# A new order of steps on all four engines from the second batch norm on, and three groups of 8 warming matmuls in place of one of 12

**Profiler page.** One profiled execution on the slowest core, in us unless ns is written; L12 is line 12 of the kernel. 1 busy time (PEld: TensorE's weight loads), 2 busy tenths in 40 slices (PEclk: granted clock), 3 DMA queues, 4 the chain that ended last, 5 costly groups with the idle time before them and its releaser, 6 DMA issues.

```text
span 276.0 us, 5046 instructions; the slowest of 8 cores (271.8 to 276.0 us)
## 1 busy us (share of the span) xinstructions
PE 249.3 (90%) x1664; PEld 148.7 (54%) x1664; DVE 237.1 (86%) x625; ACT 198.9 (72%) x355; POOL 61.6 (22%) x97
## 2 busy tenths in 40 slices
...
GB/s 153 304 311 330 325 326 277 175 4 0 1 0 2 0 1 2 0 1 2 0 2 0 0 2 0 4 232 33 205 123 144 238 29 263 5 262 212 124 224 30
...
## 3 DMA queue, kind: packets, MB, share of 16 engines
...
## 4 chain that ended last, share of the span: by engine, by line
PE 60%; ACT 13%; DVE 12%; issue 7%; DMA 6%; POOL 1%; DVEq 0%; SPq 0%; ACTq 0%
PE psX L1639 10%; PE psW L1428 7%; PE psA L1428 7%; PE psX L1428 7%; PE psF L1428 6%; ACT arena L914 6%; DMA arena<-in_x_dram 3%; ACT arena L861 3%; DMA arena<-token_weights 2%; PE psA L1614 2%; PE psX L1614 2%; PE psA L1616 2%; PE psA L1615 2%; PE psX L1616 2%; PE psX L1615 2%
## 5 line engine op out<-in xcount | busy, mean ns | idle before, releaser
L1639 PE MATMUL psX<-arena,w2f 128*128 128x392 f32 x92 | 36.5, 495 | 0.6 <-DVE arena L1365 0.6
L1365 DVE TENSOR_TENSOR arena<-arena 128x392 f32<-128x392 f32 x64 | 35.3, 576 | 1.3 <-DMA arena<-token_weights 0.7
L1428 PE MATMUL psA<-arena 128*128 128x392 f16 (+2 forms) x144 | 26.4, 340 | 2.8 <-DVE arena L1063 2.2
L914 ACT ACTIVATE arena<-arena,bh 128x1568 f32<-128x1568 f32 x16 | 24.5, 1593 | 1.6 <-DVE arena L544 1.6
L1428 PE MATMUL psX<-arena 128*128 128x392 f16 (+2 forms) x144 | 24.8, 325 | 0.0
L1428 PE MATMUL psW<-arena 128*128 128x392 f16 (+2 forms) x144 | 24.7, 325 | 0.1
L1428 PE MATMUL psF<-arena 128*128 128x392 f16 (+2 forms) x144 | 24.7, 325 | 0.0
L861 ACT ACTIVATE arena<-arena 128x784 bf16<-128x784 f32 x27 | 22.9, 848 | 0.2
L984 ACT ACTIVATE arena<-psA,rwT 128x392 f32<-128x392 f32 x32 | 18.6, 580 | 5.9 <-PE psA L1616 5.1
L818 ACT ACTIVATE arena<-arena 128x1568 bf16<-128x1568 int16 (+2 forms) x17 | 22.3, 1311 | 0.1
...
L1428 PEld LDWEIGHTS psA<-arena 128*128 128x128 f16 x144 | 14.2, 101 | 14.1 <-issue 5.2
...
## 6 DMA issues: line engine op xcount, KB each, us to landing
...
```

The costliest lines, as they stand in the source:

```text
L914: a_.activation(v, v, ACT.Tanh, bias=bh4[:, 0:1]).then_inc(s_tanh, 1)
L1365: v_.tensor_tensor(weighed[:, v % WEIGHED_RING, :], hidden[:, v % HIDDEN_RING, :], spread[:, b % SPREAD_RING, j * HALF:(j + 1) * HALF], AL ...
L1428: ins = mm(rows_of(dst[:, b, 0:HALF])[:, r0 - b * ROWS:r1 - b * ROWS, c0:c1], cw[:, c, k * P:(k + 1) * P], signs[:, r0 + down:r1 + down, c ...
L1639: mm(acc[:, 0:HALF], w2f[:, j, :], weighed[:, v % WEIGHED_RING, :], start=False, stop=(j == EXPERTS - 1)).then_inc(s_down, 1)
```

**Timings so far.**

- time, median of 3 runs: 278.28 us (277.86 to 314.41)
- the profiled execution: 278.03 us
- its span, slowest core (7): 276.0 us, the eight cores 271.8 to 276.0 us
- busy: PE, DVE, ACT, POOL: 249.3, 237.1, 198.9, 61.6 us
- granted TensorE clock, mean of a core: 0.992 to 1.000 of full speed
- chain that ended last: PE 60%, ACT 13%, DVE 12%, issue 7%, DMA 6%

**Computes.**

```python
x = conv3x3(binarize(x), binarize(w1)); x = clip(batchnorm(x, gamma1, beta1), -1, 1)
x = conv3x3(binarize(x), binarize(w2)) + residual
x = clip(batchnorm(x, gamma2, beta2), -1, 1)             # (32, 128, 28, 28), statistics over all images
t = tokens(x)                                            # (32, 784, 128)
# attention within a band of 32 tokens, 32 units
u = layernorm(t); q = u @ Wt; k = u @ Wx
e = tanh(q[:, :, None] + k[:, None] + bh) @ Wa + ba      # banded
t = t + softmax(e) @ u
# 8 experts, the 2 best for each token
u = layernorm(t); gates = normalised top-2 of softmax(u @ router_w.T)
y = u + sum over experts of gate_e * (gelu(u @ w1[e] + b1[e]) @ w2[e] + b2[e])
t = t + y
```

**Modification.**

`ORDER` is replaced as a whole, and the one group of 12 warming matmuls (`keep_warm 0 1`) becomes three of 8 (`keep_warm 0 3`, `0 2`, `0 1`), at three places. No step is added or dropped beside these, and no wait, buffer or engine of a step is changed. In front, `high_w1` and `low_w1` come first, `scale_w2` later. In the middle the steps of chain 0 come ahead of `add 1 6` and `add 1 7` of the second batch. In the experts' part `weigh`, `down`, `up` and `gelu` of neighbouring experts alternate step by step.

```diff
-WARM_UP = (15, 22, 20, 12)
+WARM_UP = (15, 22, 20, 8, 8, 8)
...
-    batch_norm 0 0, scale_w1 0 0, scale_w2 0 0, window_rstd 0 0, batch_norm 0 1, batch_norm 0 2, batch_norm 0 3,
-    batch_norm 1 0, batch_norm 1 1, batch_norm 1 2, turn_windows 0 0, turn_windows 0 1, turn_windows 0 2, clip 0
...
-    score 1 3, tanh 1 5, tanh 1 6, add 1 6, score 1 4, t1_rstd 0 0, t1_normalise 0 0, add 1 7, low_x2 0 0,
-    residual 0 0, logit_sum 0 0, top 0 0, subtract_max 0 2, top_index 0 0, turn_x2 0 0, add_values 0 1, low_w2 0
-    0, gap 0 0, score 1 5, score 1 6, logits 0 0, subtract_max 0 3, chosen 0 0, weigh_values 0 1, sum 0 2, score
-    1 7, tilt 0 0, turn_t1 0 1, turn_weights 0 0, up 0 0, up 0 1, weights 0 0, sum 0 3, round_weights 0 0,
-    rest_weights 0 0, t1_sum 0 1, inverse 0 2, divide 0 2, inverse 0 3, turn_scores 1 0, high_x2 0 0, t1_var 0
...
-    7 4, finish 6 0, weigh 7 2, up 7 5, low_product 7 1, t1_rstd 1 3, weigh 7 3, weigh 7 4, down 6 6, down 6 7,
-    weigh 7 5, up 7 6, weigh 7 6, up 7 7, down 7 0, down 7 1, high_product 7 1, low_product 7 4, down 7 2, down
-    7 3, weigh 7 7, gelu 7 6, gelu 7 7, down 7 4, low_product 7 6, down 7 5, down 7 6, down 7 7, high_product 7
-    4, high_product 7 6, finish 7 0
...
+    scale_w1 0 0, high_w1 0 0, batch_norm 0 1, low_w1 0 0, batch_norm 0 0, batch_norm 0 3, clip 0 0,
+    batch_norm 0 2, batch_norm 1 0, turn_windows 0 0, clip 0 1, batch_norm 1 1, clip 0 2, router_halves 0 0,
...
+    t1_normalise 0 0, add 1 4, turn_x2 0 0, exp 0 2, exp 0 3, score 1 3, high_x2 0 0, low_x2 0 0, residual 0
+    0, up 0 0, sum 0 2, logits 0 0, weigh_values 0 1, gelu 0 0, logit_sum 0 0, tanh 1 4, up 0 1, add_values
+    0 1, top 0 0, turn_t1 0 1, gap 0 0, top_index 0 0, gate 0 0, chosen 0 0, gelu 0 1, up 0 2, tilt 0 0,
+    square_t1 0 1, weights 0 0, inverse 0 2, up 0 3, round_weights 0 0, divide 0 2, copy_weights 0 0,
+    rest_weights 0 0, gelu 0 2, sum 0 3, widen 0 2, turn_weights 0 0, t1_sum 0 1, gelu 0 3, up 0 4,
+    keep_weights 0 0, t1_var 0 1, add 1 6, up 0 5, t1_rstd 0 1, tanh 1 5, turn_probs 0 2, low_w2 0 0,
+    t1_normalise 0 1, gelu 0 4, add 1 7, turn_x2 0 1, gelu 0 5, keep_probs 0 2, up 0 6, high_x2 0 1, score 1
...
+    weigh 7 1, up 7 5, finish 6 0, high_product 7 1, up 7 6, gelu 7 5, low_product 7 1, down 7 0, gelu 7 6,
+    weigh 7 2, down 7 1, weigh 7 3, down 7 2, weigh 7 4, weigh 7 5, high_product 7 4, down 7 3, weigh 7 6,
+    up 7 7, low_product 7 4, high_product 7 6, down 7 4, gelu 7 7, low_product 7 6, down 7 5, weigh 7 7,
+    down 7 6, residual 1 3, down 7 7, finish 7 0
```

More of the change, by code:

```diff
@@ L113 @@
 ORDER = """
-    batch_norm 0 0, scale_w1 0 0, scale_w2 0 0, window_rstd 0 0, batch_norm 0 1, batch_norm 0 2, batch_norm 0 3,
-    batch_norm 1 0, batch_norm 1 1, batch_norm 1 2, turn_windows 0 0, turn_windows 0 1, turn_windows 0 2, clip 0
-    0, clip 0 1, clip 0 2, clip 0 3, window_rstd 0 1, clip 1 0, clip 1 1, clip 1 2, window_sum 0 0, window_rstd
-    0 2, window_rstd 0 3, window_var 0 0, clip 1 3, window_sum 0 1, window_var 0 1, turn_windows 0 3, window_sum
-    0 2, window_sum 0 3, window_var 0 2, window_var 0 3, queries 0 0, keys 0 0, normalise 0 0, square_windows 0
@@ L119 @@
[L119 to L133, removed]
@@ L139 @@
[L139 to L153, removed]
@@ L154 @@
[L154 to L173, removed]
@@ L174 @@
-    gate 1 1, weights 1 1, down 3 6, down 3 7, gelu 4 2, t1_sum 1 2, square_t1 1 2, gelu 4 3, round_weights 1 1,
-    t1_var 1 2, copy_weights 1 1, gelu 4 4, gelu 4 5, gelu 4 6, widen 1 0, widen 1 1, up 4 5, up 4 6,
-    keep_weights 1 1, rest_weights 1 1, turn_weights 1 1, finish 3 0, up 4 7, up 5 0, t1_normalise 1 2, weigh 4
-    1, weigh 4 2, weigh 4 3, widen 1 2, turn_x2 1 2, down 4 0, high_x2 1 2, t1_rstd 1 0, low_x2 1 2, residual 1
-    2, weigh 4 4, logit_sum 1 2, low_product 4 1, low_product 4 4, top 1 2, gelu 4 7, add_values 1 3, turn_probs
@@ L179 @@
-    1 3, gelu 5 0, top_index 1 2, keep_probs 1 3, up 5 1, high_product 4 1, high_product 4 4, logits 1 2, gelu 5
-    1, weigh 4 5, high_t1 1 3, weigh 4 6, up 5 2, weigh_values 1 3, low_t1 1 3, gelu 5 2, down 4 1, down 4 2,
-    down 4 3, down 4 4, down 4 5, chosen 1 2, high_product 4 6, gate 1 2, up 5 3, gap 1 2, low_product 4 6, gelu
-    5 3, tilt 1 2, turn_t1 1 3, weigh 4 7, weigh 5 0, up 5 4, square_t1 1 3, weights 1 2, t1_sum 1 3, gelu 5 4,
-    gelu 5 5, copy_weights 1 2, round_weights 1 2, t1_var 1 3, up 5 5, keep_weights 1 2, rest_weights 1 2,
@@ L184 @@
-    finish 4 0, weigh 5 1, down 4 6, down 4 7, high_product 5 1, t1_normalise 1 3, low_product 5 1, gelu 5 6,
-    gelu 5 7, weigh 5 2, weigh 5 3, low_x2 1 3, high_x2 1 3, turn_weights 1 2, gelu 6 0, gelu 6 1, weigh 5 4,
-    weigh 5 5, weigh 5 6, high_product 5 4, high_product 5 6, up 5 6, up 5 7, logit_sum 1 3, low_product 5 4,
-    gelu 6 2, gelu 6 3, top 1 3, down 5 0, gate 1 3, low_product 5 6, turn_x2 1 3, gelu 6 4, down 5 1, up 6 0,
-    up 6 1, top_index 1 3, down 5 2, chosen 1 3, logits 1 3, gelu 6 5, gap 1 3, copy_weights 1 3, up 6 2, down 5
@@ L189 @@
-    3, down 5 4, weigh 5 7, t1_rstd 1 1, up 6 3, tilt 1 3, high_product 6 1, down 5 5, weights 1 3, weigh 6 0,
-    weigh 6 1, up 6 4, up 6 5, widen 1 3, keep_weights 1 3, round_weights 1 3, gelu 6 6, gelu 6 7, down 5 6,
-    down 5 7, gelu 7 0, gelu 7 1, high_product 6 4, rest_weights 1 3, turn_weights 1 3, finish 5 0, low_product
-    6 1, weigh 6 2, weigh 6 3, weigh 6 4, up 6 6, up 6 7, down 6 0, up 7 0, up 7 1, low_product 6 4, weigh 6 5,
-    weigh 6 6, t1_rstd 1 2, low_product 6 6, down 6 1, down 6 2, gelu 7 2, down 6 3, up 7 2, down 6 4, up 7 3,
@@ L194 @@
-    residual 1 3, weigh 6 7, high_product 6 6, down 6 5, gelu 7 3, gelu 7 4, weigh 7 0, gelu 7 5, weigh 7 1, up
-    7 4, finish 6 0, weigh 7 2, up 7 5, low_product 7 1, t1_rstd 1 3, weigh 7 3, weigh 7 4, down 6 6, down 6 7,
-    weigh 7 5, up 7 6, weigh 7 6, up 7 7, down 7 0, down 7 1, high_product 7 1, low_product 7 4, down 7 2, down
-    7 3, weigh 7 7, gelu 7 6, gelu 7 7, down 7 4, low_product 7 6, down 7 5, down 7 6, down 7 7, high_product 7
-    4, high_product 7 6, finish 7 0
+    scale_w1 0 0, high_w1 0 0, batch_norm 0 1, low_w1 0 0, batch_norm 0 0, batch_norm 0 3, clip 0 0,
@@ new lines @@
+    batch_norm 0 2, batch_norm 1 0, turn_windows 0 0, clip 0 1, batch_norm 1 1, clip 0 2, router_halves 0 0,
+    clip 0 3, turn_windows 0 1, square_windows 0 0, clip 1 0, clip 1 1, window_sum 0 0, turn_windows 0 2,
+    square_windows 0 1, window_var 0 0, window_sum 0 1, turn_windows 0 3, window_rstd 0 0, square_windows 0
+    2, window_var 0 1, window_sum 0 2, queries 0 0, window_rstd 0 1, square_windows 0 3, keys 0 0,
+    batch_norm 1 2, window_var 0 2, window_sum 0 3, window_rstd 0 2, batch_norm 1 3, window_var 0 3,
@@ new lines @@
+    normalise 0 0, window_rstd 0 3, normalise 0 1, normalise 0 2, spread_rstd 0 0, normalise 0 3,
+    turn_windows 1 0, clip 1 2, clip 1 3, keep_rstd 0 0, turn_windows 1 1, scale_queries 0 0, scale_keys 0
+    0, put_queries 0 0, turn_windows 1 2, add 0 2, square_windows 1 1, add 0 0, turn_windows 1 3,
+    square_windows 1 2, square_windows 1 0, keep_warm 0 0, square_windows 1 3, add 0 1, tanh 0 0, window_sum
+    1 0, tanh 0 1, add 0 3, score 0 0, tanh 0 2, score 0 1, queries 1 0, add 0 4, tanh 0 3, add 0 5, score 0
@@ new lines @@
+    2, window_sum 1 1, tanh 0 4, score 0 3, window_var 1 0, add 0 6, keep_warm 0 3, tanh 0 5, score 0 4,
+    window_var 1 1, add 0 7, window_rstd 1 1, tanh 0 6, score 0 5, window_rstd 1 0, window_sum 1 2, tanh 0
+    7, score 0 6, window_var 1 2, window_sum 1 3, window_rstd 1 2, window_var 1 3, normalise 1 0,
+    window_rstd 1 3, score 0 7, normalise 1 1, normalise 1 2, spread_rstd 1 0, normalise 1 3, keep_scores 0
+    0, turn_scores 0 0, keep_rstd 1 0, scale_queries 1 0, keys 1 0, band 0 0, put_queries 1 0, band 0 1,
@@ new lines @@
+    band_max 0 0, keep_warm 0 2, band_max 0 1, subtract_max 0 0, subtract_max 0 1, exp 0 0, scale_keys 1 0,
+    exp 0 1, scale_w2 0 0, sum 0 0, keep_warm 0 1, sum 0 1, inverse 0 0, inverse 0 1, divide 0 0, divide 0
+    1, widen 0 0, high_w2 0 0, add 1 0, widen 0 1, turn_probs 0 0, add 1 1, keep_probs 0 0, add 1 2, tanh 1
+    0, weigh_values 0 0, turn_probs 0 1, add_values 0 0, tanh 1 1, add 1 3, turn_t1 0 0, score 1 0,
+    square_t1 0 0, score 1 1, band 0 2, keep_probs 0 1, t1_sum 0 0, tanh 1 2, t1_var 0 0, band 0 3, t1_rstd
@@ new lines @@
+    0 0, band_max 0 3, band_max 0 2, subtract_max 0 2, tanh 1 3, subtract_max 0 3, score 1 2, add 1 5,
+    t1_normalise 0 0, add 1 4, turn_x2 0 0, exp 0 2, exp 0 3, score 1 3, high_x2 0 0, low_x2 0 0, residual 0
+    0, up 0 0, sum 0 2, logits 0 0, weigh_values 0 1, gelu 0 0, logit_sum 0 0, tanh 1 4, up 0 1, add_values
+    0 1, top 0 0, turn_t1 0 1, gap 0 0, top_index 0 0, gate 0 0, chosen 0 0, gelu 0 1, up 0 2, tilt 0 0,
+    square_t1 0 1, weights 0 0, inverse 0 2, up 0 3, round_weights 0 0, divide 0 2, copy_weights 0 0,
@@ new lines @@
```

(50 more changed lines are left out.)

9 lines of the change are left out of this document (added).

**Predicted.** VectorE was taken to be full in the ramp (about 125 to 186 us), TensorE from about 205 us, its work setting the time there. 278.3 - 3 - 1 + 0.5 gave about 274.8 us, range 271 to 279 us.

**Effect.** The kernel now needs 4.6% more time.

The kernel took 291.16 us (four runs, 290.73 to 291.29) against 278.07 us for the kernel before on the same chip: a ratio of 1.0464, 95% interval 1.0434 to 1.0495. It is slower by 13.1 us; 274.8 us had been forecast. Times in this document are medians of all runs, while ratios and the differences worked out from them leave out the slow runs (one die slower at a lower clock, or over 1.5% above the fastest of the same kernel).

The account below looks back on a forecast made before the run.

Parts of the forecast that it names:

- The first weighing comes 3 us sooner: Behind the second batch norm: two sums (3.8 us) go behind chain 0's gate, so hidden values are first weighed about 3 us sooner.
- 0.5 us of stalls while TensorE is full: In the regime from about 205 us, where TensorE is full: new stalls were set against the gains at 0.5 us.
- The rival that was named: Experts' part: engines only one step ahead, TensorE stopped once in each of eight chains, 0.7 to 1.3 us each; near 282 us.
- -1 us in the tail: From 266.75 us VectorE sets the pace until the last products at 270.86; finer weighing and down-projection alternation may return 1 us.
- Warming matmuls hidden: The 12 more warming matmuls on TensorE cost under 2 us, inside waits of the ramp (about 125 to 186 us).
- The premise that each step keeps its time: Whole kernel: no work is removed, every step stays on its engine, so the change can only alter who waits.

**Why the prediction was wrong.**

Forecast was 274.8 us (-3 us by an earlier first weighing, -1 in the tail, +0.5 for new stalls, warming matmuls hidden), with a chance of 0.08 for slower by over 2%. The kernel went from 278.07 to 291.16 us.

**The main cause** is where the new list puts VectorE's steps against GpSimd's and against what TensorE waits for next: VectorE's instructions are held up beside GpSimd's, and TensorE waits behind them. The new order from chain 2 on, with the order of before ahead of it, makes the kernel 8.9 us slower by itself (286.62 against 277.73 us). In the kernel after, 5.7 us of the loss arise ahead of chain 3 and 6.7 behind it. The largest single place lies between chains 3 and 4, 16.9 us instead of 10.3: four weighings lie in VectorE's list ahead of the low half of chain 3's normalised tokens, where one did, and take 4.77 us because three mask additions run on GpSimd at the same time. TensorE waits 2.75 us for that half, and its clock falls behind it, which costs another 1.7 us (15.2 us on the core whose clock stayed at 1.00); 1.9 us are matmuls that lay elsewhere before. With the mask additions moved away and the four weighings still ahead, the wait was 0.61 us. With the old order back from chain 2 on, the interval was 10.3 to 10.4 us again on all cores.

Two mechanisms act together:

- *VectorE and GpSimd hold each other up.* A clip of 0.36 us takes 2.17 beside a GpSimd instruction of 2.24 us; two subtractions take 3.71 instead of about 0.6 beside one of 3.04; two batch norms 3.10 instead of 1.29. VectorE's sums that read PSUM beside GpSimd's keep their 1.83 us. The Trainium skill says in "SBUF — State Buffer", section "Who interferes with whom", that a VectorE instruction with two inputs in SBUF contends with a GpSimd one that reads SBUF, that `tensor_scalar` can contend through modes that take both ports, and that one with at most one input in SBUF doesn't contend outside such modes. The traces agree in which steps are hit: the subtractions and weighings have two inputs in SBUF, the clip and the batch norms are `tensor_scalar`, and the sums have one input in PSUM; in which mode the `tensor_scalar` ran, no trace here shows. Ten steps moved out of such pairs brought the kernel from 291.16 to 284.77 us, about 6 of the 13.1 us; the two subtractions alone were worth 1.4 to 2.3. In the old order, making the low half of the first expert weights on GpSimd beside the batch norms cost 3.2 us: 1.8 by the batch norms' own length, the rest where the clock fell behind the wait.
- *The order itself.* With those ten steps moved, the stretch from chain 2's tokens to the end still takes 84.6 us at full clock, where the old order takes 80.1. TensorE stands for 3.4 us of it instead of 0.8; the other 1.9 us show as longer busy time of as many matmuls, which the trace doesn't split. The new experts' part without the hold-ups, behind the old front, was not run, so how its 8.9 us divide between the two mechanisms isn't measured.

The granted clock belongs to both: behind the three large waits it fell for some microseconds to half on most cores. With the waits left and matmuls put into them, the kernel took 287.87 us, so about 3.5 of the 13.1 us came by way of the clock. These shares overlap and don't add up.

Step by step:

- *The first weighing comes 3 us sooner: wrong, the step that failed first.* It came 3 to 7 us later (63.4 to 67.6 us behind the second batch norm's coefficients, before 60.2 to 61.0). The forecast counted what goes behind chain 0's gate, two sums of 1.88 us, and took for the steps in their place the durations of the old trace. But the two subtractions landed beside GpSimd's sum, and the low half of the first weights beside a clip; TensorE waited 3.26 us for chain 0's tokens. Even with these overlaps undone, the copy of chain 0's tokens came only 0.2 to 1.3 us sooner and the first weighing no sooner (60.4 to 63.3 us). For between the two lies the gate, and the new list puts steps of other chains among its steps: its weights went out to DRAM 6.2 us behind the copy before, 7.1 us in the new order even with these overlaps undone and TensorE at full clock, and 7.8 to 10.4 us in the kernel after. The forecast reckoned with that stretch as it was.
- *0.5 us of stalls while TensorE is full: mis-sized.* From chain 2's tokens on TensorE stood for 5.0 us instead of 0.8 at full clock, and the clock cost most cores 1.7 us more between chains 3 and 4. The rival that was named, one stop in each chain and about 282 us, had the direction; but the largest part is one long stop, and it comes of VectorE held up beside GpSimd ahead of a step that opens the next chain, not of each engine being one step ahead.
- *-1 us in the tail, as the finer alternation takes out waits: not borne out, though the tail is shorter.* From chain 7's tokens to the last step it took 21.0 us instead of 23.1, but it holds 8 matmuls fewer (109 against 117), which lie ahead of it now; TensorE's idle time there fell from 0.3 to under 0.1 us. The forecast read VectorE as setting the pace over 4.1 us near the end, yet TensorE was busy for 3.9 of these: there was no 1 us of waits to win.
- *Warming matmuls hidden: not contradicted.* The new groups were not taken out by themselves. 18 more at another place, ahead of the turning of chain 0's tokens, left the time as it was (284.69 against 284.77 us).
- *The premise that each step keeps its time* is what none of the terms had: VectorE's busy time rose from 237.1 to 246.8 us on the same steps. The old trace had it to see: a weighing beside GpSimd's three mask additions took 1.03 us there, where most take 0.56.

What stays open: the new order's front. With its overlaps undone and the old order behind it the kernel still takes 282.80 us, 4.3 over before by the ratio. Some 2 of these arise at the seam between the lists. The rest wasn't split. With 18 warming matmuls put into it, the same front brought chain 2's tokens at 67.6 us on cores whose clock stayed full (before 67.4), but at up to 70.1 us on others, two of which got the gate's weights late. Nor was it settled which of the weighings makes chains 4 to 7 longer: freeing GpSimd's two slowed powers there moved the wait to TensorE's queue and gained nothing (285.99 us).
